# Layer norm roots: from ScalarE square root and VectorE reciprocal to one power on GpSimd

### Which function is being tuned?

```python
def _layernorm(x, axis=-1, eps=1e-05):
    m = jnp.mean(x, axis=axis, keepdims=True)
    v = jnp.var(x, axis=axis, keepdims=True)
    return (x - m) / jnp.sqrt(v + eps)
...
    x = x + _L0_attn_ref(_layernorm(x, axis=-1), ...)
    x = x + _L0_xattn_ref(_layernorm(x, axis=-1), ctx_768, ...)
    x = x + _L0_ffn_ref(_layernorm(x, axis=-1), ...)
    x = x + _L1_attn_ref(_layernorm(x, axis=-1), ...)
    x = x + _L1_xattn_ref(_layernorm(x, axis=-1), ctx_768, ...)
    x = x + _L1_ffn_ref(_layernorm(x, axis=-1), ...)
```

### Which lines change?

Wherever a root was taken on ScalarE and inverted on VectorE, GpSimd now raises the variance to the power -0.5, with a tensor of -0.5 (`minus_half`, 128x64, set once at the start) as exponent. In `mean_and_rstd` this replaces the root, the reciprocal and a product `nmr` that nothing read. In the pipeline `root_x` and `invert_x` become one power at the end of `variance_x`; `root_o` moves to GpSimd as an addition of 0.001 and a power, and `moments_o` on VectorE keeps only its product. The tensors `nmr` and `eps_o` are gone.

```diff
@@ load_inputs
             pool.memset(sb["G3"][:, 2048:4096], 0.0)
+            pool.memset(sb["minus_half"][:], -0.5)
@@ mean_and_rstd
-            dve.wait_ge(s_rooted, 1)
-            dve.reciprocal(rstd[:], rstd[:]).then_inc(s_inv, 1)
-            dve.wait_ge(s_inv, 1)
-            dve.scalar_tensor_tensor(out=sb["nmr"][:], in0=mean[:], scalar=-1.0, in1=rstd[:], op0=ALU.mult,
-                                     op1=ALU.mult)
-
-        @block.scalar
-        def _(act):
-            act.wait_ge(s_v, 1)
-            act.activation(rstd[:], var[:], ACT.Sqrt).then_inc(s_rooted, 1)
+
+        @block.gpsimd
+        def _(pool):
+            pool.wait_ge(s_v, 1)
+            pool.tensor_tensor(rstd[:], var[:], sb["minus_half"][:], ALU.pow)
@@ attention, ScalarE
-                    b = batch(s, 12)
-                    if b is not None:
-                        root_o(b)
-                    b = batch(s, 28)
-                    if b is not None:
-                        root_x(b)
...
-            def root_x(b):
-                r = slice(8 * b, 8 * b + 8)
-                act.wait_ge(s_lv, b + 1)
-                act.activation(rstd[:, r], var[:, r], ACT.Sqrt).then_inc(s_lr, 1)
-
-            def root_o(b):
-                r = slice(8 * (b % 2), 8 * (b % 2) + 8)
-                if b == 0:
-                    act.wait_ge(s_eps, 1)
-                act.wait_ge(s_omv, 8 * b + 8)
-                act.activation(rstd_o[:, r], mv_o[:, r, 1], ACT.Sqrt, bias=sb["eps_o"][:, 0:1]).then_inc(s_root, 1)
@@ attention, VectorE
-            def invert_x(b):
-                r = slice(8 * b, 8 * b + 8)
-                dve.wait_ge(s_lr, b + 1)
-                dve.reciprocal(rstd[:, r], rstd[:, r]).then_inc(s_ln, 1)
-
             def moments_o(b):
                 r = slice(8 * (b % 2), 8 * (b % 2) + 8)
                 dve.wait_ge(s_root, b + 1)
-                dve.reciprocal(rstd_o[:, r], rstd_o[:, r]).then_inc(s_inv, 1)
-                dve.wait_ge(s_inv, b + 1)
                 dve.scalar_tensor_tensor(out=nmr_o[:, r], in0=mv_o[:, r, 0], scalar=-1.0, in1=rstd_o[:, r], op0=ALU.mult,
                                          op1=ALU.mult).then_inc(s_mo, 1)
...
-                    b = batch(s, 29)
-                    if b is not None:
-                        invert_x(b)
...
-            if paired:
-                dve.memset(sb["eps_o"][:], 1e-3).then_inc(s_eps, 1)
@@ attention, GpSimd
                 pool.tensor_tensor(var[:, r], var[:, r], dif[:, r], ALU.add).then_inc(s_lv, 1)
+                pool.wait_ge(s_lv, b + 1)
+                pool.tensor_tensor(rstd[:, r], var[:, r], sb["minus_half"][:, r], ALU.pow).then_inc(s_ln, 1)
+
+            def root_o(b):
+                r = slice(8 * (b % 2), 8 * (b % 2) + 8)
+                pool.wait_ge(s_omv, 8 * b + 8)
+                pool.tensor_scalar(rstd_o[:, r], mv_o[:, r, 1], 1e-3, None, ALU.add).then_inc(s_eps, 1)
+                pool.wait_ge(s_eps, b + 1)
+                pool.tensor_tensor(rstd_o[:, r], rstd_o[:, r], sb["minus_half"][:, r], ALU.pow).then_inc(s_root, 1)
...
+                b = batch(s, 12)
+                if b is not None:
+                    root_o(b)
                 b = batch(s, 26)
                 if b is not None:
                     variance_x(b)
```

More of the change, by code:

```diff
@@ L71, in mean_and_rstd @@
 def mean_and_rstd(nc, sb, ps, sem, name, eps):
-    s_in, s_d, s_v, s_rooted, s_inv = (sem(name + n) for n in ("_halves", "_squares", "_variance", "_rooted", "_inverted"))
+    s_in, s_d, s_v = (sem(name + n) for n in ("_halves", "_squares", "_variance"))
     st6, mean, rstd, dif, var = (sb[n] for n in ("st6", "mean", "rstd", "dif", "var"))
@@ L126, in attention @@
     s_bo, s_boc, s_pre = S("bias_out"), S("bias_out_ready"), S("x_biased")
-    s_ost, s_omv, s_root, s_inv, s_mo, s_z, s_zg, s_xo = (S("o_" + n) for n in (
-        "stats", "mean", "rooted", "inverted", "moments", "normed", "scaled", "added"))
+    s_ost, s_omv, s_root, s_mo, s_z, s_zg, s_xo = (S("o_" + n) for n in (
+        "stats", "mean", "rooted", "moments", "normed", "scaled", "added"))
     s_ctx, s_eps, s_yd, s_xs = S("ctx_loaded"), S("o_eps"), S("y_divided"), S("x_stats")
-    s_lm, s_lh, s_lq, s_lv, s_lr, s_ln = (S("ln_" + n) for n in ("sums", "halves", "quarter", "variance", "rooted", "inverted"))
+    s_lm, s_lh, s_lq, s_lv, s_ln = (S("ln_" + n) for n in ("sums", "halves", "quarter", "variance", "inverted"))
     mean, rstd, dif, var, st6 = (sb[n] for n in ("mean", "rstd", "dif", "var", "st6"))
@@ L1833, in decoder_kernel @@
         sbuf("st6", [P, NT, 6])
-        for name in ("mean", "rstd", "nmr", "dif", "var"):
+        for name in ("mean", "rstd", "minus_half", "dif", "var"):
             sbuf(name, [P, NT])
@@ L1837, in decoder_kernel @@
         sbuf("mv_o", [P, 16, 2])
-        for name, width in (("rstd_o", 16), ("nmr_o", 16), ("eps_o", 1)):
+        for name, width in (("rstd_o", 16), ("nmr_o", 16)):
             sbuf(name, [P, width])
```

### What does the profiler show before the change?

One profiled execution on the slowest core, in us unless ns is written; L12 is line 12 of the kernel. 1 busy time (PEld: TensorE's weight loads), 2 busy tenths in 40 slices (PEclk: granted clock), 3 DMA queues, 4 the chain that ended last, 5 costly groups with the idle time before them and its releaser, 6 DMA issues. The chain is left out here.

```text
span 1542.8 us, 44968 instructions
## 1 busy us (share of the span) xinstructions
PE 1369.2 (89%) x18394; PEld 915.6 (59%) x18450; DVE 1182.5 (77%) x2497; ACT 826.2 (54%) x1334; POOL 538.4 (35%) x629
## 2 busy tenths in 40 slices
PE   3999999999999869978999999966775687899998
PEld 1777777777777623334777777743652244566665
DVE  5788888988888768974888888864688785466564
ACT  2567666766555337744766756426663374333331
POOL 2255666552322086605644635300441002322100
PEclk9999999999999979998999999758997797999999
DMA  6102210101010000000000000000000001423523
GB/s 251 22 19 61 60 21 19 22 18 20 17 20 19 9 0 1 1 1 11 16 16 18 17 17 17 9 1 1 3 3 1 0 1 24 90 71 80 130 72 98
DMA packets 25532, 49.28 MB, mean 32 GB/s; under 512 B 7408, under 2 KB 8432, under 8 KB 24688
## 3 DMA queue, kind: packets, MB, share of 16 engines
q1 hardware_dynamic: 25328, 46.40, 12.5%
HBM read 29.59 MB, written 4.72 MB: 22 GB/s over the span
## 5 line engine op out<-in xcount | busy, mean ns | idle before, releaser
L510 DVE TENSOR_REDUCE sb_ring<-banks 128x16 f32<-128x1024 f32 x192 | 234.1, 1219 | 55.1 <-PE banks L256 33.6
L414 ACT ACTIVATE sb_ring<-banks 128x1024 f32<-128x1024 f32 x192 | 196.7, 1024 | 141.5 <-PE banks L280 138.3
L513 DVE TENSOR_TENSOR sb_ring<-banks,sb_ring 128x1024 f32<-128x1024 f32 x192 | 235.1, 1224 | 6.6
L304 PE MATMUL banks<-sb_ring 128*64 128x18 f32 x6144 | 219.4, 215 | 2.6 <-DVE sb_ring L525 2.6
L304 PEld LDWEIGHTS banks<-sb_ring 128*64 128x64 f32 x6144 | 201.0, 141 | 33.2 <-issue 33.1
L280 PE MATMUL banks<-sb_pack_first,sb_ring 128*128 128x128 f32 x1536 | 210.9, 281 | 3.3 <-ACT sb_ring L408 1.8
L280 PEld LDWEIGHTS banks<-sb_pack_first,sb_ring 128*128 128x128 f32 x1536 | 173.0, 143 | 51.8 <-issue 49.1
L672 POOL TENSOR_SCALAR sb_ring<-sb_x,sb_mean,sb_rstd 128x128 f32<-128x128 f32 x120 | 95.5, 800 | 212.9 <-PE banks L216 212.9
L256 PE MATMUL banks<-sb_G,sb_ring 32*64 32x256 f32 x3072 | 133.9, 405 | 6.4 <-DVE sb_ring L513 3.5
L1735 POOL TENSOR_SCALAR sb_ring<-sb_x,sb_mean,sb_rstd 128x128 f32<-128x128 f32 x56 | 45.6, 831 | 238.1 <-PE banks L1562 238.1
L756 POOL TENSOR_SCALAR sb_G<-sb_G 128x512 bf16<-128x512 f32 (+1 forms) x48 | 92.2, 1920 | 75.7 <-ACT sb_G L485 74.0
(11 more groups left out here) (275 smaller groups left out, 2668.1 us busy)
## 6 DMA issues: line engine op xcount, KB each, us to landing
sb_G<-scratch_comb SPq DMA_DIRECT2D x64, 256.0 KB, 5.7
sb_G<-sb_ring SPq DMA_DIRECT2D x736, 16.0 KB
sb_x<-in_x SPq DMA_DIRECT2D x8, 512.0 KB, 8.7
out_x<-sb_x SPq DMA_DIRECT2D x8, 512.0 KB
sb_G<-in_ctxT SPq DMA_DIRECT2D x4, 768.0 KB, 5.4
sb_G<-in_pack_early SPq DMA_DIRECT2D x1, 2688.0 KB, 16.2
sb_pack_rest<-in_pack_rest SPq DMA_DIRECT2D x1, 2399.5 KB, 21.4
scratch_comb<-sb_ring SPq DMA_DIRECT2D x8, 64.0 KB, 1.5
```

What stands on the lines that cost most here:

```text
L304: mm = pe.matmul(OB[h, 2 * VW * c:2 * VW * c + 2 * VW], lhsT=pt[:, t % 2, P * c + 64 * b:P * c + 64 * b + 64], rhs=vb[:, g % 2, j, b, c, : ...
L414: act.activation(pt[:, t % 2, :].rearrange("p (g n) -> p g n", g=2), sb["banks"][:, 4:6, :], ACT.Exp).then_inc(s_exp, 1)
L510: dve.tensor_reduce(out=nmx[:, t % 2, :].rearrange("p (g h) -> p g h", g=4), in_=scores, axis=AX.X, op=ALU.max).then_inc(s_max, 1)
L513: dve.tensor_tensor(heads(sx[:, t % 2, :]), scores, nmx[:, t % 2, :].rearrange("p (g h) -> p g h", g=4) .unsqueeze(3).to_broadcast([P, 4, ...
```

### How fast was the old version?

| | before |
|---|---|
| median of 3 runs | 1541.17 us (1535.68 to 1542.11) |
| the profiled execution | 1544.58 us, span 1542.8 us |
| TensorE matmul busy | 1369.2 us (89%) |
| VectorE busy | 1182.5 us (77%) |
| ScalarE busy | 826.2 us (54%) |
| GpSimd busy | 538.4 us (35%) |
| mean granted TensorE clock | 0.942 of full speed |

### Faster or slower?

The edit cost 3.6% of the run time.

| | before | after |
|---|---|---|
| median | 1538.43 us (1529.22 to 1542.11, 4 runs) | 1591.41 us (1590.81 to 1592.85, 4 runs) |
| ratio to before | | 1.0355, 95% interval 1.0306 to 1.0405 |
| span of the profiled execution | 1542.8 us | 1589.0 us |
| GpSimd busy | 538.4 us | 618.1 us |
| ScalarE busy | 826.2 us | 787.2 us |

The kernel became slower by 53 us in the medians and by 46.2 us between the two profiled spans.

What follows compares the result with a forecast made beforehand. It took the kernel, where the pipeline's roots lie, to be bound by the loop between TensorE and VectorE. 1541.2 - 2 (VectorE's work) + 5 (the five normalisations) gave about 1544 us, range 1534 to 1556.

Steps and rivals of the forecast that it cites:

- The five normalisations between stages are fully exposed: Between stages, the 1.13 us path from variance's end to last product's end goes; one power on 64 columns comes.
- The power on 64 columns takes 2 to 2.5 us: At five normalisations: ten times VectorE's 0.23 us product, so 1 to 1.4 us more each, 5 to 7 in all.
- The bad case: A power of 5 us on 64 columns costs 19 us, near 1558, and would delay VectorE's moments too.
- deleting ScalarE's table loads is worth about nothing: In the pipeline, a root's two loads of 1.28 us fall in slack; two exponentials take 7.40 us, no more than ordinary.
- VectorE's shorter work gives 2 us: In 16 pipeline places, a reciprocal and short wait go, 0.2 us each where not hidden: 2 us off in all.
- GpSimd's additions fit as long as eight columns stay below 1.5 us: In the pipeline, 24 short added instructions fit GpSimd's idle time while a power of eight columns stays below about 1.5 us.

### Why was the prediction wrong?

The main cause of the outcome: a power of two tensors on GpSimd takes 0.159 us for each column of float32, 10.59 us for the 64 columns of a normalisation between two stages, and at these five places all other engines wait for it. It replaced a root, a reciprocal and an unused product whose chain took 1.13 us. From the first mean to the first use of the inverse root four of the stages grew by 9.32 to 9.37 us, so some 47 us in five. Between the medians it is 53 us, or 51 against a later median of before, of 19 runs (1540.4). Of what is beyond the 47, 2.4 us are in the causal attention, which is 11.7 us late up to its 60th of 64 steps; the clock of TensorE has a part in the rest that is not separated. Between the two profiled spans it is only 46.2 us, as in the profiled execution of the kernel before the last 40 us of the causal attention ran at a granted clock of 0.50 (0.71 after the change). With the power in these five places alone the kernel took 1590.5 us, with the power in the pipeline alone 1539.2, and with the full change but the five powers on eight of 64 columns 1540.7, beside 1540.4 before.

Point by point:

- *The five normalisations between stages are fully exposed, and 1.13 us of path goes there.* Right in what matters. After the change VectorE stood for 11.01 us until the next stage opened, with the power ending 0.3 us before that. The 1.13 us were a little too much, as TensorE's six filling matmuls ended in the first block at 22.27 us, 0.22 behind the last product; with a power of only eight columns the first use came 3.46 us after the first mean, 3.02 before. Taken from the estimated power, the 1.13 leave 0.9 to 1.4 us, which was rounded to 1 to 1.4.
- *The power on 64 columns takes 2 to 2.5 us, ten times VectorE's product.* This is the step that failed. The term was taken as 5 to 7 us for the five places and was 47. No row of the kernel before had a power, and the multiple of another engine's product was no bound. The bad case that was named, 5 us on 64 columns and near 1558 us in all, was half of what was measured, and the range ended at 1556, even short of that case, and missed 1591. What the trace did offer was that GpSimd does 128x8 in 0.20 us for an addition; it said nothing of a power, which took 1.67 us in the same form, eight times as long, and the excess grows with the columns.
- *In the pipeline, deleting ScalarE's table loads is worth about nothing.* Right: the loads around the roots are gone, ScalarE is 22 us less busy in 260, and three steps across a root take 11.14 us, as before. The Trainium skill, ScalarE: Activation LUTs, section "What ACT_TABLE_LOAD costs", gives about 1283 ns for a load, and the trace of the kernel before agrees (1283 ns each). The load was wholly in time that ScalarE had to spare.
- *VectorE's shorter work gives 2 us.* Too high, if it gives anything: with only the pipeline changed the ratio was 1.0002 (0.9983 to 1.0021). VectorE and TensorE wait for each other there, and 16 reciprocals of 0.2 us in 128 steps of about 3.9 us are not seen.
- *GpSimd's additions fit as long as eight columns stay below 1.5 us.* The power of eight was 1.67 us and fitted all the same: one ended at 95.05 us, VectorE used it at 95.23, and its next maximum came 3.74 us after the last, the length of a step before the change too.
- The figure that was forecast, 1544 against 1541, had the sign right, but 0.64 of the chances stood on no change beyond half a per cent and 0.25 on slower. An operation without a measured price on the path of all engines, five times over, should have had a far wider range upwards.
- Two effects were not in the sum. Ahead of the first stage TensorE stood for 9.65 us and began the stage at the lower of its two clock levels: 0.50 granted from 31.0 to 34.5 us, where the kernel before had 1.00 from 22.5 to 26.0. The Trainium skill, TensorE: Matmul & The Clock Gate, Part 1, has an idle engine fall back to 1.2 GHz, and by this stretch the trace agrees. With 43 instead of 6 filling matmuls beside each power, which reach to the first power's end, the first stage began at 1.00 and took 532.4 us instead of 533.9; the median was 3.1 us lower, but the rest of that can't be put down to it. With the powers on eight of 64 columns, though, TensorE had stood for only 0.74 us and the first seven matmuls still took 3.15 us, as after the change (3.14), so the long wait is not all that decides this. The four other stages began at 0.50 before the change too. The other effect is a wait of 6 to 7 us of GpSimd's first arithmetic instruction behind a partition reduction; it moved from the causal attention's first addition to the power. With a power of eight columns, which has the same wait in front of it, about 0.6 us of it stayed as a loss.

### What carries over to other kernels?

Price an instruction by its operation, its engine and its columns together; a cheap row of the same form on the same engine says nothing of a power. Where a block ends with all engines meeting, one slow instruction costs its full length, so put small work there on whatever finishes first, even at the price of a table load; a slow engine's spare time is only worth something inside a pipeline that has other work. Where no row has the price, the range has to reach to several times the guess.

### What did the runs show of the hardware?

- GpSimd's power of two float32 tensors: 1.67 us on 128x8, 10.59 us on 128x64, the same within 0.05 us in every place and run; an addition on 128x8 is 0.20 us.
- The first arithmetic instruction on GpSimd behind the partition reduction that ends the feed-forward stage stood for 6 to 7 us without a releaser: 7.17 us at an addition before the change; after it, 6.25 us between the variance's end and the power's start. It is the same with a power of eight columns. The Trainium skill, GPSIMD Engine Reference, section 2.1, puts about 6 us on the first call to freshly loaded code, with no instruction of its own in the profile; that such a load is the cause was not tried here, only the length agrees.
- In the first of the five waits filling matmuls held the clock when they reached to its end: with 4.13 us idle behind 28 of them the clock was 0.50 in the stretch that followed, with 43 of them (0.32 us idle) it was 1.00.
- The last steps of the causal attention varied by 6 us between two executions with the same code there, 335.39 us in all with a granted clock of 0.50 in the last 40 us and 329.03 with 0.74. A difference between two profiled spans carries this; the medians carry less of it.
